# Nine full products for the convolution of the first and last tile, and ten identity products in a wait

**Profiler page.** One profiled execution on the slowest core, in us unless ns is written; L12 is line 12 of the kernel. 1 busy time (PEld: TensorE's weight loads), 2 busy tenths in 40 slices (PEclk: granted clock), 3 DMA queues, 4 the chain that ended last, 5 costly groups with the idle time before them and its releaser, 6 DMA issues.

```text
span 271.8 us, 4786 instructions; the slowest of 8 cores (268.6 to 271.8 us)
## 1 busy us (share of the span) xinstructions
PE 226.3 (83%) x1695; PEld 206.9 (76%) x1695; DVE 177.3 (65%) x482; ACT 109.9 (40%) x307; POOL 93.6 (34%) x122
## 2 busy tenths in 40 slices
PE   0059859999799899299999974999999899999960
PEld 0026858899698787188989964989999789999950
DVE  0055992899995888889998789999783413413000
ACT  0025001103567520135554437445352655587750
POOL 0001970003689643510322177033115212133533
PEclk9999975999979999779999999999998599999995
DMA  3999999999797960059799029930000010000000
GB/s 76 220 315 281 355 309 315 333 238 302 186 345 260 262 235 12 0 151 274 268 244 306 1 64 226 248 104 0 1 2 0 0 23 0 2 0 2 0 21 10
DMA packets 15783, 40.70 MB, mean 150 GB/s; under 512 B 3056, under 2 KB 5136, under 8 KB 15760
## 3 DMA queue, kind: packets, MB, share of 16 engines
q1 hardware_dynamic: 12752, 37.69, 47.5%
q10 hardware_dynamic: 3008, 2.71, 4.0%
HBM read 39.86 MB, written 0.53 MB: 149 GB/s over the span
## 4 chain that ended last, share of the span: by engine, by line
PE 53%; DVE 17%; POOL 9%; DMA 6%; issue 5%; ACT 5%; ACTq 4%; POOLq 0%; DVEq 0%
PE bank L699 52%; DVE xb L1157 6%; DMA xb<-in_x 6%; POOL acc L685 3%; DVE xb L1175 3%; ACT hid L901 3%; POOL w_lo L665 2%; ACTq L930 2%; POOL cls_hid L661 2%; POOL rstd L608 2%; ACTq L557 2%; DVE xb L1186 1%; DVE prod L1266 1%; DVE terms L1203 1%; ACT scaled L901 1%
## 5 line engine op out<-in xcount | busy, mean ns | idle before, releaser
L901 ACT ACTIVATE hid<-bank,b1s 128x256 f32<-128x256 f32 (+2 forms) x160 | 57.1, 433 | 48.6 <-PE bank L699 46.2
L699 PE MATMUL bank<-w2s,hid 128*128 128x128 f32 x512 | 66.6, 279 | 1.0 <-ACT scaled L901 0.7
L699 PEld LDWEIGHTS bank<-w2s,hid 128*128 128x128 f32 x512 | 62.0, 194 | 2.1 <-issue 1.2
L685 POOL TENSOR_TENSOR acc<-acc,scaled 128x256 f32<-128x256 f32 (+1 forms) x40 | 29.7, 744 | 82.9 <-ACT scaled L901 81.9
L1157 DVE TENSOR_TENSOR xb<-xb 128x1024 f32<-128x1024 f32 x40 | 50.5, 1287 | 3.0 <-DMA xb<-in_x 2.9
L699 PE MATMUL bank<-spread_sb,terms 128*128 128x128 f32 (+5 forms) x180 | 30.0, 333 | 5.8 <-DVE terms L1203 5.7
L699 PEld LDWEIGHTS bank<-spread_sb,terms 128*128 128x128 f32 (+1 forms) x180 | 28.0, 235 | 7.6 <-DVE terms L1203 6.9
L699 PE MATMUL bank<-xn_hi,w_hi 128*128 128x256 f32 x96 | 31.4, 327 | 1.4 <-DVE xn_lo L1292 0.8
L1175 DVE TENSOR_TENSOR xb<-xb 128x384 f32<-128x384 f32 (+2 forms) x32 | 29.8, 930 | 0.7
L699 PE MATMUL bank<-xn_lo,w_hi 128*128 128x256 f32 x96 | 27.7, 288 | 0.0
L699 PE MATMUL bank<-xn_hi,w_lo 128*128 128x256 f32 x96 | 27.6, 288 | 0.0
(11 more groups left out here) (129 smaller groups left out, 315.1 us busy)
## 6 DMA issues: line engine op xcount, KB each, us to landing
xb<-in_x SPq DMA_DIRECT2D x48, 512.0 KB, 11.0
xb<-in_x SPq DMA_DIRECT2D x24, 256.0 KB, 9.8
xb<-in_x ACTq DMA_DIRECT2D x8, 256.0 KB, 14.7
w_stage<-in_w SPq DMA_DIRECT2D x8, 256.0 KB, 13.9
w2s<-in_w SPq DMA_DIRECT2D x8, 256.0 KB, 14.3
spread_sb<-in_spread SPq DMA_DIRECT2D x1, 736.0 KB, 15.6
out_dram<-ot ACTq DMA_DIRECT2D x6, 64.0 KB, 3.3
hid<-in_w_proj SPq DMA_DIRECT2D x1, 256.0 KB, 4.9
```

What stands on the lines that cost most here:

```text
L685: eng.tensor_tensor(acc[:, g % 2, 0:nt], acc[:, g % 2, 0:nt], scaled[:, k % 2, 0:nt, :], ALU.add)\
L699: return nc.tensor.matmul(o, lhsT, rhs, start=start, stop=stop)
L901: return nc.scalar.activation(o, i, f, **kw)
```

**Timings so far.**

- time, median of 3 runs: 276.94 us (276.16 to 277.38)
- the profiled execution's own time: 273.81 us
- its span, slowest core: 271.8 us
- spans of the 8 cores: 268.6 to 271.8 us
- TensorE busy: 226.3 us (83%)
- VectorE busy: 177.3 us (65%)
- ScalarE busy: 109.9 us (40%)
- GpSimd busy: 93.6 us (34%)
- mean granted TensorE clock, slowest core: 0.933
- chain that ended last, share of TensorE: 53%

**Computes.**

```python
# tokens: depthwise 3x3 convolution, then the mean over windows of 8x8 pixels
y = lax.conv_general_dilated(x, conv_w, (1, 1), padding=[(1, 1), (1, 1)], feature_group_count=C, ...) + conv_b
h = lax.reduce_window(y, 0.0, lax.add, (1, 8, 8, 1), (1, 8, 8, 1), 'VALID') / 64      # (128, 64, 128)
h = concatenate([cls_tok, h], axis=1)
# mixer: 3 stages of causal convolution over the tokens by FFT, each times a projection
h = h + attn(layernorm(h), W_proj, W_filt)
# FFN: LayerNorm, gate, 8 experts (128 -> 512 -> 128, gelu), the best 2 weighted, LayerNorm
h = h + ffn(layernorm(h), ...)
```

**Patch.** For the first and the last tile the two halves of nine products each (64 rows) become nine products of all 128 rows and 128 columns, with nine matrices of their own (whole). All matrices are loaded early as int8 (2,624 columns, 0.34 MB in place of 0.74 MB in fp32) into the place of the last two experts' W1, and ScalarE casts them to fp32: first the nine whole ones, and after the first convolution, into the same buffer, those of the other tiles. The loads of experts 6 and 7 wait for the second cast. For the last tile the whole matrices are loaded again, in fp32 (0.59 MB), after the seventh convolution. In the second group ten identity products (bridge) stand on TensorE between the last inverse DFT and the transpose of xhat. The scheduler has the new stages and durations, so the order of the stages is computed anew.

```diff
+            put("DMA", 1000, 0, "load_spread")
+            put("DMA", 2000, 0, "load_mixer")
...
+    put("DMA", 2500, 0, "load_whole", after=[("conv", TILES - 2, 0)])
...
+    for n in range(2):
+        put("ACT", (1300, 1700)[n], (-11, 0)[n], "spread_cast", 0, n,
+            [("load_spread", 0, 0), ("conv", 0, 0) if n else None])
...
-            put("PE", 4100 if nt == 1 else 2500, w, "conv", t, 0,
+            put("PE", 2100 if nt == 1 else 2500, w, "conv", t, 0,
...
+        if g == 1:
+            put("PE", 225 * BRIDGE, w, "bridge", g, 0, [("idft", g, (STAGES - 1, nt - 1)), ("gelu", 0, (NE - 1, 1))])
...
+    both = (down, np.eye(NWIN), up)
+    whole = [np.einsum("pq,hjk->hpjqk", np.kron(np.eye(IMG), both[a]), both[b].reshape(2, HALF, NWIN)).reshape(P, P)
+             for a in range(3) for b in range(3)]
...
             for e in range(NE):
+                if e == SPREAD_HOME:
+                    eng.wait_ge(S["spread_cast"], 2)
...
+            eng.wait_ge(S["conv_summed"], TILES - 1)
+            eng.dma_start(spread[:, 0:TERMS * P], whole_d).then_inc(S["spread_loaded"], 16)
...
+                if t < 2:
+                    eng.wait_ge(S["spread_cast"], t + 1)
+                if t == TILES - 1:
+                    eng.wait_ge(S["spread_loaded"], 32)
                 wait(eng, S["pooled_ready"], g - 1)
+                if plain(g):
+                    o = bank[CONV_BANK][:, g % 2 * N:g % 2 * N + P]
+                    for n in range(TERMS):
+                        last = mm(o, terms[:, n, :], spread[:, n * P:(n + 1) * P], n == 0, n == TERMS - 1)
+                    last.then_inc(S["conv_summed"], 1)
+                    return
...
+                if stage == "bridge":
+                    eng.wait_ge(S["gelu_done"], PAIRS * NE)
+                    for _ in range(BRIDGE):
+                        mm(bank[FFN1_BANK[1]][:, 0:P], ident[:, :], wc[:, 0:P])
...
+                if stage == "spread_cast":
+                    lo, n = ((0, TERMS * P), (TERMS * P, pair_cols))[k]
+                    eng.wait_ge(S["spread_loaded"], 16)
+                    wait(eng, S["conv_summed"], k)
+                    act(spread[:, 0:n], spread_8[:, lo:lo + n]).then_inc(S["spread_cast"], 1)
```

More of the change, by code:

```diff
@@ L45 @@
 FFN1_COLS = 256
+SPREAD_HOME = NE - 2
 F32 = mybir.dt.float32
@@ L148 @@
 WARM = 110
+BRIDGE = 10
 HOP = 280
@@ L185, in stage_graph @@
         if t == 0:
-            put("DMA", 3800, 0, "load_mixer")
+            put("DMA", 1000, 0, "load_spread")
+            put("DMA", 2000, 0, "load_mixer")
         if t == 2:
             for e in range(NE):
-                put("DMA", 1700, 0, "load_w", 0, e)
+                put("DMA", 1700, 0, "load_w", 0, e, [("spread_cast", 0, 1) if e == SPREAD_HOME else None])
+    put("DMA", 2500, 0, "load_whole", after=[("conv", TILES - 2, 0)])
     first = -20
@@ L229, in stage_graph @@
                     [("whole", t, WHOLE_ADDS - 1), ("coef_copy", 0, 0), old("conv", t - 1)])
-            put("PE", 4100 if nt == 1 else 2500, w, "conv", t, 0,
-                [("terms", t, TERM_OPS - 1), old("pooled", g - 2), ("load_mixer", 0, 0)])
+            put("PE", 2100 if nt == 1 else 2500, w, "conv", t, 0,
+                [("terms", t, TERM_OPS - 1), old("pooled", g - 2),
+                 ("spread_cast", 0, 0 if t == 0 else 1), ("load_whole", 0, 0) if t == TILES - 1 else None])
         w = urgency - 10
@@ L377, in shape_constants @@
         "iota": np.tile(np.arange(NE, dtype=np.float32), (P, 1)),
-        "spread": np.concatenate(spread, 1).astype(np.float32),
+        "spread": np.concatenate(whole + spread, 1).astype(np.int8),
+        "whole": np.concatenate(whole, 1).astype(np.float32),
     }
@@ L387, in build @@
 def build(nc, x, cls_row, cls_col_d, conv_w, conv_b, w_proj, w_filt, w_gate, w1, b1, w2, b2_blocks,
-          ln_g, ln_b, out_g, out_b, ident_d, centre_d, dft_d, idft_d, pe_mats_d, iota_d, spread_d, out):
+          ln_g, ln_b, out_g, out_b, ident_d, centre_d, dft_d, idft_d, pe_mats_d, iota_d, spread_d, whole_d, out):
     ctx = ExitStack()
@@ L422, in build @@
         coef_all = sb("coef_all", [P, TERMS, CH])
-        spread = sb("spread_sb", [P, spread_d.shape[1]])
+        pair_cols = spread_d.shape[1] - TERMS * P
+        spread = sb("spread_sb", [P, pair_cols])
         terms = sb("terms", [P, TERMS, CH])
@@ L434, in build @@
         w1_stage = sb("w1_stage", [P, NE, HID])
+        spread_8 = w1_stage[:, SPREAD_HOME:NE, :].rearrange("p e n -> p (e n)").bitcast(mybir.dt.int8)\
+            [:, 0:spread_d.shape[1]]
         by_ch = sb("by_ch", [P, N])
@@ L512, in build @@
         CLS_FFN2_BANK = FFN2_BANK[0]
-        S = {n: sem(n) for n in """consts_loaded mixer_loaded out_w_loaded fills coef_steps
-            rows_added cols_added whole_added terms_ready half_summed conv_summed diag_ready coef_spread coef_ready
+        S = {n: sem(n) for n in """consts_loaded spread_loaded spread_cast mixer_loaded out_w_loaded fills coef_steps
+            rows_added cols_added whole_added terms_ready conv_summed diag_ready coef_spread coef_ready
             pooled_ready pooled_transposed h0_ready norm_steps projected proj_copied
@@ L546, in build @@
                  (ln_gc[:, :], ln_g), (ln_bc[:, :], ln_b)]
-        mixer_w = [(dft[:, :, :], dft_d.rearrange("p (a b) -> p a b", a=2)),
-                   (idft[:, :, :], idft_d.rearrange("p (a b) -> p a b", a=2)), (spread[:, :], spread_d),
+        mixer_w = [(spread_8, spread_d), (dft[:, :, :], dft_d.rearrange("p (a b) -> p a b", a=2)),
+                   (idft[:, :, :], idft_d.rearrange("p (a b) -> p a b", a=2)),
                    (b2s[:, :, :], b2_blocks), (b1s[:, :, :], b1)]
         out_w = [(out_gr[:, :], out_g.partition_broadcast(P)), (out_br[:, :], out_b.partition_broadcast(P))]
-        CONSTS, MIXER_W, OUT_W = 16 * len(consts + small), 16 * len(mixer_w), 16 * len(out_w)
+        CONSTS, MIXER_W, OUT_W = 16 * len(consts + small), 16 * (len(mixer_w) - 1), 16 * len(out_w)
         windows = x.rearrange("b (i r) (j m) c -> (b i) r j (m c)", r=POOL, m=POOL)
@@ L583, in _ @@
             load_tile(0)
-            for dst, src in mixer_w:
-                eng.dma_start(dst, src).then_inc(S["mixer_loaded"], 16)
+            for n, (dst, src) in enumerate(mixer_w):
+                eng.dma_start(dst, src).then_inc(S["mixer_loaded" if n else "spread_loaded"], 16)
             for t in (1, 2):
@@ L752, in convolve @@
                 eng.wait_ge(S["terms_ready"], TERM_OPS * (t + 1))
-                if t == 0:
-                    eng.wait_ge(S["mixer_loaded"], MIXER_W)
+                if t < 2:
+                    eng.wait_ge(S["spread_cast"], t + 1)
+                if t == TILES - 1:
+                    eng.wait_ge(S["spread_loaded"], 32)
                 wait(eng, S["pooled_ready"], g - 1)
-                o = bank[CONV_BANK][:, g % 2 * N:g % 2 * N + nt * P].rearrange("p (m j) -> p m j", j=NWIN)
[L757 to L777, removed]
@@ new lines, in convolve @@
+                if plain(g):
[4 more added lines that the diff above has]
+                    return
+                o = bank[CONV_BANK][:, g % 2 * N:g % 2 * N + nt * P].rearrange("p (m j) -> p m j", j=NWIN)
+                h, at = t - GROUP_START[g], 0
+                pieces = []
@@ new lines, in convolve @@
+                for a in range(3):
+                    for b, lo, width in COL_TERMS:
+                        size = NWIN if (a, b) == (1, 1) else width
+                        pieces.append((a, b, lo, width, size, at))
+                        at += BLOCKS * size
+                pieces.sort(key=lambda piece: piece[0:2] != (1, 1))
+                for a, b, lo, width, size, at in pieces:
+                    m = spread[:, at:at + BLOCKS * size].rearrange("p (m j) -> p m j", j=size)
+                    first = (a, b) == (1, 1) and h == 0
+                    j0 = h * HALF - lo
+                    j1 = j0 + (NWIN if first else width)
+                    j0, j1, cut = max(j0, 0), min(j1, NWIN), max(-j0, 0)
+                    last = mm(o[:, :, j0:j1], terms[:, 3 * a + b, :], m[:, :, cut:cut + j1 - j0], first,
+                              h == 1 and (a, b) == (2, 2))
```

**Estimate beforehand.** From about 50 us TensorE's own time was taken to set the end, before that the first tile's chain. Terms 3.0 + 3.5 + 2.5 + 1.5 = 10.5 us, from 276.9 to 266.4 us, range 262.0 to 271.5.

**After the run.** Change in run time: -3.0%.

The kernel after takes 267.91 us (median of 4 runs, 266.96 to 269.17) where the kernel before took 276.55 us beside it (274.27 to 277.38). The ratio is 0.970, with a 95% interval of 0.963 to 0.978. The kernel is faster by 8.6 us.

What follows compares the result with a forecast made beforehand.

Steps and rivals of the forecast that it cites:

- The first tile: First tile's convolution at half clock: 7.9 to 3.9 us, minus 4.0; second cast on ScalarE may cost 1; net minus 3.0.
- The last tile: Last tile's convolution: 5.83 to 2.3 us at full clock, minus 3.5; clock staying up behind it, about 2.5 more.
- the 2.5 us for the half clock behind them: Stretch behind the last convolution, to 218.5 us, at 0.50 before: if the clock stays up, about 2.5 us gained.
- The second group's wait: Ten products, some 2.4 us, cut TensorE's idle 5.21 us to 2.8; clock kept up would give 2 us, counted 1.5.
- a risk to the other side: Recomputed order and later seventh-expert weights place stages and loads badly in first 90 us, clock falls: near 279 us; slower 0.04.

**Why the prediction was right, and where it was not.**

The forecast was 266.4 us (262.0 to 271.5), faster by 10.5 us; measured were 267.91 us, faster by 8.6. The direction and the range held. The main cause of the outcome is that the first and the last convolution run as nine products of all rows instead of eighteen of half height. With that part alone, in the old order and without the identity products, the kernel took 0.968 of the time before (0.966 to 0.971), against 0.970 (0.963 to 0.978) for the whole change.

Times of stretches below are medians over the 8 cores of one execution of each kernel, where no single core is named.

**The first tile, forecast at 3.0 us: right in kind, too small.** The step was that 36 instructions at half clock become 18 at half clock, which saves 4.0 us, and that the cast of the next matrices on ScalarE costs 1 us of it. The stretch from the first convolution to the end of group one went from 56.5 to 51.8 us, 4.7 us. The convolution itself gave 3.5 (6.8 to 3.3), near the 4.0 of the forecast, though in two of the cores it ran fully at the high clock, in 2.27 us. What the step lacked was the clock behind it: in the profiled core of the kernel before it was 0.50 until about 48 us, and the projection of the pooled tokens behind the convolution took 1.92 us; in the kernel after it was up again by 44 us and the projection took 1.02. In the 8 cores it is 1.91 to 1.92 us against 1.02 to 1.20. On ScalarE the cast delayed the transposed tokens (h0) by 0.55 us: from the bias's start to h0's start it is 1.59 us, against 1.04. VectorE could follow, as forecast; its wait fell from 4.90 to 1.15 us. When the half products were put back in the first tile alone, with the casts kept, the ratio went back from 0.970 to 0.992. Its first stretch was then 58.2 us, 1.6 more than in the kernel before with the new stage order alone (56.6), which has no casts. Single cores of both kernels stand near either value, by the clock, so how much of the 1.6 us the casts cost stays open.

**The last tile, forecast at 6.0 us: right in kind, too large.** From the start of the last convolution to the next experts it was 7.9 us before and is 4.2 now, 3.7 us, and all that comes behind is unchanged (50.0 and 50.1 us). Two terms were mis-sized. The 5.83 us of the half-height products were those of one core; the median of the 8 cores is 5.15 us, so the products gave 2.9 (5.15 to 2.27) and not 3.5. And the 2.5 us for the half clock behind them were counted as if nothing but TensorE's rate set that stretch; it gave 0.8. In the kernel after TensorE waits there, first on ScalarE's gelu and then on VectorE's confidences (the weights of the best two experts):

```profile
209.21 0.38 PE L725 MATMUL bank<-xn_hi,w_hi 128*128 128x256 f32 x1 [0.48 <-ACT hid L934]
...
211.22 0.28 PE L919 MATMUL bank<-ident_sb,conf 128*16 128x128 f32 x1 [1.06 <-DVE conf L1151]
```

From the first expert product to the transpose of the confidences it was 4.3 us at half clock (213.9 to 218.2) and is 4.1 us at full clock (207.1 to 211.2). A faster TensorE arrived early and waited. With the half-height products put back in the last tile alone, the time from the last convolution to these experts went from 4.2 to 9.3 us.

**The second group's wait, forecast at 1.5 us: the size held for the identity products, the sum left out what came with them.** The step was that the ten products keep the clock up across TensorE's wait for the norm. Without them the clock fell there in all 8 cores, with them in one, and the stretch from group one to the last convolution was 113.4 and 111.9 us: 1.5 us. The products do not make it sure: over four kernels that have them the clock fell in 9 of 32 cores, and those cores took 113.4 us where the others took 111.7. But the same stretch was 112.0 us before. The new durations in the scheduler had changed the order of the stages, and the kernel before in that order alone needs 113.5 us there; the order costs in this stretch the 1.5 us that the products earn. It can be seen where it goes: products of the cls token moved into the second group's wait, and 4 us of expert products moved out of the third group's, so that TensorE waits 4.95 us there where it waited 1.37. The step that failed is the picture "ten products, 2.4 us, cut the idle time from 5.2 to 2.8": it took everything around the wait to be in place. The prediction named the new order only as a risk to the other side, with no term in the sum; alone it makes the kernel before slower by 1.4% (0.8 to 1.9).

**Does the clock cost time behind the third group's wait?** No. The clock is 0.50 behind that wait of 4.95 us in the kernel after. With sixteen more identity products in it the clock stayed up and the convolution behind took 2.63 us in place of 4.7, but waits of 0.70 and 1.28 us opened, and the stretch to the last convolution was 44.6 us, as in four other kernels whose clock fell there (44.8 in the kernel after).

Together: 4.7 + 3.7 and 0.1 from the middle, in the profiled executions, against 3.0 + 6.0 + 1.5 forecast. That the sum came within 2 us of the measured 8.6 is in part luck: 1.7 us too little at the first tile stood against 2.3 too much at the last and 1.4 too much in the middle.

**What to carry to other kernels.**

A low clock is worth money only where TensorE's own rate ends the stretch. Before the gain of a higher clock is written down, look for what arrives next: here 2.5 us were counted at the last tile and 0.8 came; behind the third group's wait about 2 us were expected of a higher clock and none came.

Where a change alters the durations of a list scheduler, cost the order as a change of its own: compare the lists around every wait, and run the old work in the new order once. Here that run was 1.4% slower than the kernel before, and the new products in the old order, with no identity products, took 0.968 of its time, as little as the whole change (0.970).

One profiled core is a sample. Read the same row in all 8 before it becomes a term: the last convolution was 5.83 us in the core that I used and 5.15 in the median. The same holds for the clock: with the ten identity products it fell behind the second group's wait in one core of the kernel after, and in three of 8 when nothing but the last tile's products was changed.

**What the runs showed of the hardware.**

- The clock fell from 1.00 to 0.50 while TensorE was busy without a gap. In the kernel before it was 1.00 from 205 to 208 us and 0.50 from 209 to 211, with TensorE busy 2.94 of 3.00 and 2.00 of 2.00 us; from 205.4 to 211 us it did nothing but products of 64 rows. With them put back in the last tile of the kernel after it stayed at 0.50 over 6 us of unbroken work. With products of all 128 rows in the same place it stayed at 1.00 in all 8 cores. The Trainium skill (TensorE: Matmul & The Clock Gate, Why this matters for your kernels) advises against long idle gaps between bursts of matmuls, to avoid drops in the middle of a kernel. The second group's wait agrees in direction: with 2.61 us of idle time the clock fell in all 8 cores, with the wait filled to 0.37 us it fell in one core of 8 in the kernel after, and in 9 of 32 over the four kernels with that filling. At the last tile, avoiding gaps was not enough. Whether the height of the products, their width (64 or 80 columns, in all but two of the 36), the way their columns are spaced in memory, or several of these made the difference was not tried. The two stretches in the kernel before:

```profile
205.00:208.00 3.00, 2.94 (x25) 2.62 (x24) 1.06 (x7) 1.50 (x4) 2.06 (x3) 1.00 0.00 0
209.00:211.00 2.00, 2.00 (x11) 2.00 (x10) 0.00 (x0) 0.00 (x0) 0.19 (x1) 0.50 0.00 0
```

- At half clock an instruction of 64 rows and 64 to 80 columns took as long as one of 128 rows and 128 columns. Two first convolutions that ran at 0.50 from start to end show it, one in a core of the kernel before and one in a core of the kernel after: 36 in 8.22 us and 18 in 4.21 us, 0.23 us each. So the eighteen half products cost twice the nine full ones at the same clock. The same page (same section) says that a single product of 32 rows takes the time of one of 128; the rows here agree for 64:

```profile
35.11 8.22 PE L699 MATMUL bank<-spread_sb,terms 64*128 64x128 f32 x36 [3.78 <-DVE terms L1203]
...
35.19 4.21 PE L725 MATMUL bank<-spread_sb,terms 128*128 128x128 f32 x18 [4.10 <-DVE terms L1241]
```

- The first convolution of the kernel after took 2.3 to 4.2 us in the 8 cores of one execution, by whether and when the clock fell around it, after an idle wait of 3.0 to 4.3 us. It stayed up in the two cores that had waited 3.04 and 3.50 us and fell in the six that had waited 3.69 to 4.28; but with the full products in the old order it also fell in a core that had waited 2.58. This moves differences between kernels by about 1 us: the first stretch is 50.7 to 51.8 us in four kernels that do the same work there in the same order.
